# Folding each column group on GpSimd at once: eight short adds a tile instead of two long ones

## The chip, the cores and the metric

The kernel runs on one core of a Trainium2 chip. The metric is the time of one execution on the device in microseconds (us); lower is better. Five engines work side by side and are ordered by semaphores alone: TensorE (PE; its weight loads are listed as PEld), VectorE (DVE), ScalarE (ACT), GpSimd (POOL) and SyncE (SP), which here only issues transfers.

## The reference, cut to what matters

For each of 1024 examples, 32 embedding rows of 32 numbers are gathered, and two "cross" layers combine them. Layer 1 pairs the fields with each other, layer 2 pairs the fields with layer 1's 128 outputs; both are followed by relu, and the sum over the 32 dimensions of the embedding gives 256 features. A small network with 16 dense features on top gives one number per example.

```python
e = jnp.stack([tbl_f[ids[:, f]] for f in range(32)], axis=1)      # (1024, 32, 32)
x0 = prev = e
for W in (filter_0, filter_1):                                    # (1024, 128), (4096, 128)
    z = jnp.einsum('bhd,bmd->bhmd', x0, prev)
    z = z.reshape(b, h * m, d)
    cur = jax.nn.relu(jnp.einsum('bpd,pn->bnd', z, W))
    prev = cur; outs.append(cur)
z = jnp.sum(jnp.concatenate(outs, axis=1), axis=-1)               # (1024, 256)
h = jnp.concatenate([z, dense_ctx], axis=1)
h = jnp.maximum(h @ W_top1 + b_top1, 0.0)
h = jnp.maximum(h @ W_top2 + b_top2, 0.0)
y = h @ W_top3
```

## The kernel before, in words

The batch is cut into 8 batch tiles of 128 examples, and each of those into 8 tiles of 4 embedding dimensions, so there are T = 64 tiles. In a tile a column group is one of its 4 dimensions (`DG = 4`), and the examples lie along the 128 partitions for layer 2.

Layer 2 of a tile has 16 positions (`PAIRS = 16`), four for each column group. At each position TensorE multiplies layer 1's output (`p_hi`, `p_lo`) with the weights of 4 fields into `a_bank` and with those of 4 more fields into `d_bank`, three matmuls of 512 columns each (lines 827 to 829). ScalarE scales the four 128-column blocks of `a_bank` by their field's number of the example (line 432, into `scaled`). VectorE scales those of `d_bank` likewise and adds the two (line 691, into `mixed`), and then counts `d_added` up. Each product has 3 banks of its own on TensorE's side: TensorE waits for `a_scaled` and `d_added` of three positions before. Both engines run extra steps at fixed positions of the tile, written out by hand in constants at the top (layer 1 of the next tile, the turning of the next batch tile, VectorE's `sum_layer2` of the tile before at position 9).

GpSimd adds up what VectorE left. `mixed` is a ring of 8 slots of 512 columns, two column groups long. In GpSimd's `tile(t)`, for each group j, it adds slots 0 and 1 into `pair[0]`, slots 2 and 3 into `pair[1]`, then the two pairs into `a_sum[:, j, :]` (4 fields x 128 columns), and issues one gather of embedding rows for a later batch tile (line 333), as long as there are any: 46 of the 256 are issued ahead of the first tile. At the end of the tile it folds all four groups in one instruction each: 4 x 512 columns to 4 x 256 (the instruction's output has 1024 columns), then to 4 x 128 (512 columns), which is `a_part` for the tile. All adds go through the helper `add`, so all have line 337; the tiles' names tell them apart. `add` counts `pool_summed` up by one, and GpSimd waits on its own count before it reads what it wrote.

Three others use that count. VectorE, before the first position of a group, waits until GpSimd has made the two pair adds of the group two before, so that the ring's slots are free. VectorE's `sum_layer2` (line 663, or 660 for the first tile of a batch tile) waits for the last step of a tile and adds relu of `a_part` to `sum2`; it counts `combined` up, which GpSimd waits for before it writes that half of `a_part` again. ScalarE waits for the last tile's group sums ahead of writing `h2`, which lies in `mixed`.

After the last tile come the folds of the last batch tile and the small network (lines 907 to 928 on TensorE, 540 to 557 on ScalarE, 750 on VectorE), in two halves of 512 examples.

Of the kernel before, what the change touches and what calls it, by code (L numbers as in the profile page):

```python
# [29 lines left out]
N = 128  # L30
P = 128
BT = B // P
DG = 4
TPB = D // DG
T = BT * TPB
# [19 lines left out]
EARLY = 22  # L55
ROLLED_BY_ACT = ((0, 0), (0, 4))
ROLLED_BY_DVE = ((0, 1), (0, 2), (0, 3), (1, 0), (1, 1), (1, 2), (1, 3), (1, 4))
POOL_OPS = 3 * DG + 2
SQUARES = 2

SPLIT_HIGH_AT = ((3, 6), (0, 1, 2, 3, 4, 5, 6, 7))
# [7 lines left out]
def build_cin_tower(nc, dense_t, ids, tables, w0_pairs, w0_swapped, w0_last, w1, wt1, bt1, wt2, bt2, wt3, out):  # L69
    ctx = ExitStack()  # L70
    with ctx:
        def sb(name, shape, dt=F32):
            return ctx.enter_context(nc.sbuf_tensor(name, shape, dt))

        def sem(name):
            return ctx.enter_context(nc.semaphore(name))
# [25 lines left out]
        a_sum = sb("a_sum", [P, DG, HG * N])  # L102
        a_part = sb("a_part", [P, 2, DG, N])
# [114 lines left out]
        pool_summed = sem("pool_summed")  # L218
        combined = sem("combined")
# [11 lines left out]
        def wait(eng, semaphore, value):  # L231

            if value > 0:
                eng.wait_ge(semaphore, value)
# [7 lines left out]
        def pool_steps(t, k):  # L242
            return POOL_OPS * t + k

# [72 lines left out]
        @block.gpsimd  # L317
        def _(pool):
            nc.gpsimd.memset(ident[:, :], 0.0).then_inc(ident_made, 1)
            pool.wait_ge(ident_made, 1)  # L320
            nc.gpsimd.affine_select(out=ident[:, :], in_=ident[:, :], compare_op=ALU.not_equal, fill=1.0,
                                    base=0, pattern=[[-1, P]], channel_multiplier=1).then_inc(ident_made, 1)
            pool.wait_ge(ids_in, 16)

            def gather(n):

                b, f = n // F, n % F
                if f == 0 and b >= 2:
                    pool.wait_ge(e_ready, len(KEEP_AT) * (b - 1))
                    pool.wait_ge(turned, 2 * (b - 1))  # L330
                if f == 0 and b == 2:
                    pool.wait_ge(spread, 2 * (CHUNKS + 1))
                nc.gpsimd.indirect_dma_start(landing[b % 2][:, f, :], None, tables[f], bass.IndirectOffsetOnAxis(  # L333
                    ap=ids_all[:, b, f:f + 1], axis=0)).then_inc(gathered_early if n < EARLY else gathered[b % 2], 16)

            def add(out_, in0, in1):
                nc.gpsimd.tensor_tensor(out_, in0, in1, ALU.add).then_inc(pool_summed, 1)  # L337

            def tile(t):
                for j in range(DG):  # L340
                    ring = HALF * (j % 2)
                    at = 3 * j
                    for half in range(2):
                        pool.wait_ge(d_added, group_no(t, HALF * j + 2 * half + 2))
                        if half == 0:
                            wait(pool, pool_summed, pool_steps(t, at))
                        add(pair[:, half, :], mixed[:, ring + 2 * half, :], mixed[:, ring + 2 * half + 1, :])
                    pool.wait_ge(pool_summed, pool_steps(t, at + 2))
                    add(a_sum[:, j, :], pair[:, 0, :], pair[:, 1, :])
                    if GATHERED_FIRST + DG * t + j < BT * F:  # L350
                        gather(GATHERED_FIRST + DG * t + j)
                pool.wait_ge(pool_summed, pool_steps(t, 3 * DG))
                add(a_sum[:, :, 0:2 * N], a_sum[:, :, 0:2 * N], a_sum[:, :, 2 * N:4 * N])
                pool.wait_ge(pool_summed, pool_steps(t, 3 * DG + 1))
                wait(pool, combined, t - 1)
                add(a_part[:, t % 2, :, :], a_sum[:, :, 0:N], a_sum[:, :, N:2 * N])

            for n in range(GATHERED_FIRST):
                gather(n)
            for t in range(T):  # L360
                tile(t)

        @block.scalar
        def _(act):
# [171 lines left out]
            for half in range(2):  # L536
                cols = slice(half * HALF_B, (half + 1) * HALF_B)
                if half == 1:
                    act.wait_ge(cols_folded, 2 * BT)
                    nc.scalar.activation(feat1h[:, cols], feat1_cols[:, cols], ACT.Copy).then_inc(feat_hi, 1)  # L540
                    features2_high(1)
                for c in range(H1 // P):
                    step += 1
                    act.wait_ge(tower_done, step)
                    product = a_bank[step % 2][:, :, :].rearrange(flat)
                    nc.scalar.activation(h1h[:, c, cols], product, ACT.Relu, bias=bt1_sb[:, c:c + 1])
                    nc.scalar.activation(h1[:, c, cols], product, ACT.Relu,
                                         bias=bt1_sb[:, c:c + 1]).then_inc(tower_out, 1)
                act.wait_ge(pool_summed, pool_steps(T - 1, 3 * DG))
                for c in range(H2 // P):  # L550
                    step += 1
                    act.wait_ge(tower_done, step)
                    nc.scalar.activation(h2[:, c, cols], a_bank[step % 2][:, :, :].rearrange(flat),
                                         ACT.Relu, bias=bt2_sb[:, c:c + 1]).then_inc(tower_out, 1)
                step += 1
                act.wait_ge(tower_done, step)
                nc.scalar.activation(y_sb[:, cols], a_bank[step % 2][0:1, :, :].rearrange(flat),
                                     ACT.Copy).then_inc(tower_out, 1)

        @block.vector  # L560
        def _(dve):
# [93 lines left out]
            def sum_layer2(t):  # L655

                dve.wait_ge(pool_summed, pool_steps(t, POOL_OPS))
                new = a_part[:, t % 2, :, :].rearrange(flat)
# [18 lines left out]
            def tile(t):  # L677
                dve.wait_ge(e_ready, kept(t))
                for at in range(PAIRS):
                    j, g, n = at // HALF, at % HALF, group_no(t, at)  # L680
                    slot = at % (2 * HALF)

                    if g == 0:
                        wait(dve, pool_summed, pool_steps(t, 3 * j - 4) if j >= 2 else
                             pool_steps(t - 1, 3 * j + 8) if t > 0 else 0)
                    dve.wait_ge(d_done, n + 1)
                    dve.wait_ge(a_scaled, n + 1)
                    for h in range(HG):
                        field = j * F + 2 * HG * g + HG + h
                        cols = slice(h * N, (h + 1) * N)  # L690
                        last = nc.vector.scalar_tensor_tensor(  # L691
                            out=mixed[:, slot, cols], in0=d_bank[bank_no(t, at)][:, h, :],
                            scalar=e_ring[:, t % (2 * TPB), field:field + 1], in1=scaled[:, slot, cols],
                            op0=ALU.mult, op1=ALU.add)
                    last.then_inc(d_added, 1)

                    if t == 0 and at == 0:
                        low_product(1, 0)
                    if t + 1 < T:
                        if at in Z_AT and t > 0:  # L700
                            products(t + 1, Z_AT.index(at) + 1)
                        if at == LO3_AT:
                            low_product(t + 1, 3)
                        if at == STACK_AT:
                            stack_low(t + 1)
                        if at == P_LO_AT:
                            low_part(t + 1)
                        if at == SUM1_AT:
                            sum_layer1(t + 1)
                    if t + 2 < T:  # L710
                        if at == Z0_AT:
                            products(t + 2, 0)
                        if at == LO0_AT:
                            low_product(t + 2, 0)
                    if t + 2 >= T and at in SPLIT_LOW_AT[t % 2]:
                        split_low((t % 2) * len(SPLIT_LOW_AT[0]) + SPLIT_LOW_AT[t % 2].index(at))
                    if t + 1 == T and at == FEATURES2_AT:
                        features_low(0, 2)
                    if at == SUM2_AT and t > 0:
                        sum_layer2(t - 1)  # L720
                    if t > 0 and t % TPB == 0 and at in FOLD2_AT:
                        fold_layer2(t // TPB - 1, FOLD2_AT.index(at))
                    if t > TPB and t % TPB == 1 and at in FOLD1_AT:
                        fold_layer1(t // TPB - 1, FOLD1_AT.index(at))
# [246 lines left out]
```

## Time and profile before

| | before |
|---|---|
| median of 3 runs | 1720.62 us (1718.74 to 1721.94) |
| the profiled execution | 1721.52 us |
| its span in the trace | 1719.5 us |
| TensorE matmul, weight load | 97%, 77% of the span |
| VectorE | 90% |
| ScalarE | 82% |
| GpSimd | 87% |

The busy share of an engine is the time in which it worked, over the span. For TensorE's matmuls the ends are modelled, so that neighbouring ones overlap. Idle time of an engine is listed with what ended it ("releaser"). The sum over a group of instructions of one kind is given with the mean of one in ns.

### The profile page before, as it was taken

The page shows a single profiled execution, that of the slowest core. Times are in us where ns is not written, and L with a number is a line of the kernel's source. Part 1 is how long each engine was busy: PE and PEld are TensorE (multiplying, and loading weights), DVE is VectorE, ACT ScalarE, POOL GpSimd, SP SyncE. Part 2 cuts the span into 40 slices and gives each one's busy share as a digit, 9 for nine tenths or more (in the row PEclk, how much of TensorE's full clock was granted, in tenths as well). Part 3 has the DMA queues.
Part 4 walks back from the last instruction along what each step waited for, and adds up shares of the span by engine and source line. Part 5 has one row for each costly group of instructions (what it writes and reads, how often), then busy time and mean ns, then how long its engine had stood idle before and what let it go on. Part 6 is the DMA issues. An engine that isn't in the chain of part 4 may idle for free.

```text
span 1719.5 us, 28370 instructions
## 1 busy us (share of the span) xinstructions
PE 1663.9 (97%) x7072; PEld 1315.5 (77%) x7072; DVE 1546.8 (90%) x4820; ACT 1407.3 (82%) x4605; POOL 1496.5 (87%) x1158
## 2 busy tenths in 40 slices
PE   0999999999999999999999999999999999999998
PEld 0777877877877877787777787787787778778775
DVE  2799989999999999999999999999999999999894
ACT  4788888888878888888888888888888888888894
POOL 7799998999989989999989999999998997787782
PEclk9999999999999999999999999999999999999999
DMA  3311221212211121111221122121211112111100
GB/s 76 80 48 58 55 74 53 65 49 67 65 51 48 65 74 48 60 62 37 83 65 47 52 61 74 47 64 58 64 60 58 49 55 80 45 49 62 58 1 1
DMA packets 66945, 97.52 MB, mean 57 GB/s; under 512 B 8602, under 2 KB 25530, under 8 KB 66779
## 3 DMA queue, kind: packets, MB, share of 16 engines
q1 hardware_dynamic: 58586, 91.49, 15.3%
q0 software_dynamic: 8192, 4.21, 2.9%
q8 instruction: 56, 0.92, 0.2%
q14 instruction: 111, 0.90, 0.1%
HBM read 89.38 MB, written 6.30 MB: 56 GB/s over the span
## 4 chain that ended last, share of the span: by engine, by line
PE 95%; POOL 2%; ACT 2%; issue 1%; DVE 0%; DMA 0%; DVEq 0%; ACTq 0%
PE d_bank L827 14%; PE a_bank L827 13%; PE a_bank L828 13%; PE a_bank L829 13%; PE d_bank L829 13%; PE d_bank L828 13%; PE l_bank L809 6%; POOL landing L333 2%; PE l_bank L813 2%; PE l_bank L814 2%; PE l_bank L815 2%; PE l_bank L818 1%; ACT scaled L432 1%; PE a_bank L921 1%; PE a_bank L910 0%
## 5 line engine op out<-in xcount | busy, mean ns | idle before, releaser
L432 ACT ACTIVATE scaled<-a_bank,e_ring 128x128 f32<-128x128 f32 x4096 | 1168.5, 380 | 242.2 <-PE a_bank L829 235.2
L691 DVE SCALAR_TENSOR_TENSOR mixed<-d_bank,e_ring,scaled 128x128 f32<-128x128 f32 x4096 | 1128.6, 346 | 108.8 <-ACT scaled L432 106.0
L337 POOL TENSOR_TENSOR pair<-mixed 128x512 f32<-128x512 f32 x512 | 660.3, 1304 | 121.6 <-DVE mixed L691 106.8
L827 PE MATMUL a_bank<-w1h,p_hi 128*128 128x512 f32 x1024 | 452.2, 442 | 0.0
L827 PE MATMUL d_bank<-w1h,p_hi 128*128 128x512 f32 x1024 | 402.3, 393 | 4.2 <-DVE mixed L691 4.2
L828 PE MATMUL a_bank<-w1l,p_hi 128*128 128x512 f32 x1024 | 399.8, 390 | 0.0
L829 PE MATMUL a_bank<-w1h,p_lo 128*128 128x512 f32 x1024 | 399.7, 390 | 0.0
L829 PE MATMUL d_bank<-w1h,p_lo 128*128 128x512 f32 x1024 | 399.2, 390 | 0.0
L828 PE MATMUL d_bank<-w1l,p_hi 128*128 128x512 f32 x1024 | 398.9, 390 | 0.0
L337 POOL TENSOR_TENSOR a_sum<-pair 128x512 f32<-128x512 f32 x256 | 343.3, 1341 | 20.1
L333 POOL DMA_INDIRECT landing<-in_tbl,ids_all x256 | 254.4, 994 | 46.8 <-issue 14.9
L828 PEld LDWEIGHTS a_bank<-w1l,p_hi 128*128 128x128 f32 x1024 | 192.6, 188 | 65.2 <-issue 30.3
L827 PEld LDWEIGHTS a_bank<-w1h,p_hi 128*128 128x128 f32 x1024 | 192.4, 188 | 64.9 <-issue 30.4
L827 PEld LDWEIGHTS d_bank<-w1h,p_hi 128*128 128x128 f32 x1024 | 192.2, 188 | 58.2 <-DVE mixed L691 18.1
L829 PEld LDWEIGHTS a_bank<-w1h,p_lo 128*128 128x128 f32 x1024 | 192.1, 188 | 41.8
L829 PEld LDWEIGHTS d_bank<-w1h,p_lo 128*128 128x128 f32 x1024 | 192.2, 188 | 40.3
L828 PEld LDWEIGHTS d_bank<-w1l,p_hi 128*128 128x128 f32 x1024 | 192.2, 188 | 39.5
L337 POOL TENSOR_TENSOR a_sum<-a_sum 128x1024 f32<-128x1024 f32 x64 | 154.8, 2418 | 1.9
L809 PE MATMUL l_bank<-z,w 128*128 128x512 f32 x256 | 130.7, 592 | 0.7 <-issue 0.7
L337 POOL TENSOR_TENSOR a_part<-a_sum 128x512 f32<-128x512 f32 x64 | 83.1, 1298 | 5.0
L610 DVE TENSOR_TENSOR z<-x_bank,xb 128x512 f32<-128x512 f32 x124 | 85.1, 687 | 0.0
L663 DVE SCALAR_TENSOR_TENSOR sum<-a_part,sum 128x512 f32<-128x512 f32 x56 | 65.9, 1177 | 0.0
(135 smaller groups left out, 1092.7 us busy)
## 6 DMA issues: line engine op xcount, KB each, us to landing
xb<-x_rows SPq DMA_DIRECT2D x310, 256.0 KB
landing<-in_tbl,ids_all POOLq DMA_INDIRECT x256, 3.1
x_rows<-x_t SPq DMA_DIRECT2D x32, 128.0 KB
x_rows<-x_t SPq DMA_DIRECT2D x32, 64.0 KB
landing<-in_wt SPq DMA_DIRECT2D x1, 512.0 KB, 6.4
e_ring<-in_wt SPq DMA_DIRECT2D x1, 512.0 KB, 11.3
mixed<-in_w_pairs SPq DMA_DIRECT2D x1, 256.0 KB, 3.3
mixed<-in_w_swapped SPq DMA_DIRECT2D x1, 256.0 KB, 2.9
```

Of the source, the lines that this page charges most:

```text
L333: nc.gpsimd.indirect_dma_start(landing[b % 2][:, f, :], None, tables[f], bass.IndirectOffsetOnAxis(ap=ids_all[:, b, f:f + 1], axis=0)).the ...
L337: nc.gpsimd.tensor_tensor(out_, in0, in1, ALU.add).then_inc(pool_summed, 1)
L432: last = nc.scalar.activation(scaled[:, at % (2 * HALF), h * N:(h + 1) * N], a_bank[bank_no(t, at)][:, h, :], ACT.Copy, scale=e_ring[:, t ...
L610: nc.vector.tensor_tensor(to, one, other, ALU.mult).then_inc(z_ready, 1)
L663: nc.vector.scalar_tensor_tensor(out=sum2[:, :], in0=new, scalar=0.0, in1=sum2[:, :], op0=ALU.max, op1=ALU.add).then_inc(combined, 1)
L691: last = nc.vector.scalar_tensor_tensor(out=mixed[:, slot, cols], in0=d_bank[bank_no(t, at)][:, h, :], scalar=e_ring[:, t % (2 * TPB), fie ...
L809: nc.tensor.matmul(l1_bank[:, :], w0[:, i, :], z[:, i, :], start=first, stop=False)
L813: nc.tensor.matmul(l1_bank[:, :], w0h[:, i, :], z_hi[:, i, :], start=first, stop=False)
L814: nc.tensor.matmul(l1_bank[:, :], w0l[:, i, :], z_hi[:, i, :], start=False, stop=False)
L827: nc.tensor.matmul(o, p_hi[:, par, cols], hi, start=True, stop=False)
L828: nc.tensor.matmul(o, p_hi[:, par, cols], lo, start=False, stop=False)
L829: return nc.tensor.matmul(o, p_lo[:, par, cols], hi, start=False, stop=True)
```

## The change

GpSimd no longer folds at the end of the tile. Right after a group's sum it folds that group's 512 columns to 256 and these to 128, and only then issues the gather. Each new add waits for the one before it. The wait for `combined` stands ahead of the first group's second fold. A tile now has 20 steps of `pool_summed` instead of 14, and the other engines' waits are renumbered; ScalarE's in the tail now waits for the last step of all.

```diff
-POOL_OPS = 3 * DG + 2
+GROUP_OPS = 5
+POOL_OPS = GROUP_OPS * DG
...
             def tile(t):
                 for j in range(DG):
                     ring = HALF * (j % 2)
-                    at = 3 * j
+                    at = GROUP_OPS * j
...
                     pool.wait_ge(pool_summed, pool_steps(t, at + 2))
                     add(a_sum[:, j, :], pair[:, 0, :], pair[:, 1, :])
+                    pool.wait_ge(pool_summed, pool_steps(t, at + 3))
+                    add(a_sum[:, j, 0:2 * N], a_sum[:, j, 0:2 * N], a_sum[:, j, 2 * N:4 * N])
+                    pool.wait_ge(pool_summed, pool_steps(t, at + 4))
+                    if j == 0:
+                        wait(pool, combined, t - 1)
+                    add(a_part[:, t % 2, j, :], a_sum[:, j, 0:N], a_sum[:, j, N:2 * N])
                     if GATHERED_FIRST + DG * t + j < BT * F:
                         gather(GATHERED_FIRST + DG * t + j)
-                pool.wait_ge(pool_summed, pool_steps(t, 3 * DG))
-                add(a_sum[:, :, 0:2 * N], a_sum[:, :, 0:2 * N], a_sum[:, :, 2 * N:4 * N])
-                pool.wait_ge(pool_summed, pool_steps(t, 3 * DG + 1))
-                wait(pool, combined, t - 1)
-                add(a_part[:, t % 2, :, :], a_sum[:, :, 0:N], a_sum[:, :, N:2 * N])
...
-                act.wait_ge(pool_summed, pool_steps(T - 1, 3 * DG))
+                act.wait_ge(pool_summed, pool_steps(T - 1, POOL_OPS))
...
                     if g == 0:
-                        wait(dve, pool_summed, pool_steps(t, 3 * j - 4) if j >= 2 else
-                             pool_steps(t - 1, 3 * j + 8) if t > 0 else 0)
+                        wait(dve, pool_summed, pool_steps(t, GROUP_OPS * (j - 2) + 2) if j >= 2 else
+                             pool_steps(t - 1, GROUP_OPS * (j + 2) + 2) if t > 0 else 0)
```

## Rows read from the trace of the kernel before

**Rows 1.** The page's head: busy time and share of each engine.
```profile
span 1719.5 us, 28370 instructions
PE 1663.9 (97%) x7072; PEld 1315.5 (77%) x7072; DVE 1546.8 (90%) x4820; ACT 1407.3 (82%) x4605; POOL 1496.5 (87%) x1158
```
**Rows 2.** By stretch: PE, PEld, DVE, ACT, POOL busy (instructions); clock, DMA share, GB/s.
```profile
700.00:900.00 200.00, 200.00 (x851) 158.41 (x850) 186.20 (x586) 168.39 (x558) 183.09 (x142) 1.00 0.19 59
```
**Rows 3.** Waits, 100 to 1400 us: who for whom, us in all, times, longest.
```profile
DVE mixed L691 <- ACT scaled L432: 80.9, 143, 1.2
POOL pair L337 <- DVE mixed L691: 44.3, 61, 1.4
...
PEld d_bank L827 <- DVE mixed L691: 12.1, 32, 0.4
```
**Rows 4.** `a_part`, 100 to 1400 us: ns min/median/max, first and last start.
```profile
L337 POOL TENSOR_TENSOR a_part<-a_sum x51: 1283/1292/1302, 115.8 to 1386.9; 128x512 f32<-128x512 f32 x51
L663 DVE SCALAR_TENSOR_TENSOR sum<-a_part,sum x45: 681/1467/1798, 124.9 to 1396.1; 128x512 f32<-128x512 f32 x45
```
**Rows 5.** GpSimd's groups, 100 to 1400 us: busy us, mean ns, idle before.
```profile
L337 POOL TENSOR_TENSOR pair<-mixed 128x512 f32<-128x512 f32 x410 | 525.3, 1297 | 55.5 <-DVE mixed L691 44.3 <-POOL a_part L337 0.4
...
L333 POOL DMA_INDIRECT landing<-in_tbl,ids_all x205 | 204.9, 999 | 30.5 <-POOL a_sum L337 5.2 <-issue 1.2
L337 POOL TENSOR_TENSOR a_sum<-a_sum 128x1024 f32<-128x1024 f32 x51 | 123.1, 2414 | 0.9
L337 POOL TENSOR_TENSOR a_part<-a_sum 128x512 f32<-128x512 f32 x51 | 65.9, 1293 | 4.0
```
**Rows 6.** GpSimd in order of time, end of a tile: start us, us, what.
```profile
713.20 2.54 POOL L337 TENSOR_TENSOR pair<-mixed 128x512 f32<-128x512 f32 x2
...
717.26 0.96 POOL L333 DMA_INDIRECT landing<-in_tbl,ids_all  x1 [0.15 <-POOL a_sum L337]
718.22 1.32 POOL L337 TENSOR_TENSOR pair<-mixed 128x512 f32<-128x512 f32 x1
719.94 1.29 POOL L337 TENSOR_TENSOR pair<-mixed 128x512 f32<-128x512 f32 x1 [0.40 <-DVE mixed L691]
721.32 1.30 POOL L337 TENSOR_TENSOR a_sum<-pair 128x512 f32<-128x512 f32 x1
722.76 0.96 POOL L333 DMA_INDIRECT landing<-in_tbl,ids_all  x1
723.74 2.42 POOL L337 TENSOR_TENSOR a_sum<-a_sum 128x1024 f32<-128x1024 f32 x1
726.24 1.29 POOL L337 TENSOR_TENSOR a_part<-a_sum 128x512 f32<-128x512 f32 x1
727.67 1.29 POOL L337 TENSOR_TENSOR pair<-mixed 128x512 f32<-128x512 f32 x1
```
**Rows 7.** Waits, 1400 to 1670 us, mostly tiles without gathers.
```profile
POOL pair L337 <- DVE mixed L691: 49.4, 41, 2.0
```
**Rows 8.** GpSimd's groups of the whole span: its smallest instructions.
```profile
L321 POOL TENSOR_SCALAR_AFFINE_SELECT ident<-ident 128x128 f32<-128x128 f32 x1 | 0.3, 282 | 0.2 <-POOL ident L319 0.2
...
L959 POOL MEMSET const-uint8-127<- 128x1 uint8 x1 | 0.1, 118 | 0.0
```
**Rows 9.** In order of time, the tail from 1675 us.
```profile
1688.13 2.74 POOL L337 TENSOR_TENSOR a_sum<-a_sum 128x1024 f32<-128x1024 f32 x1
...
1688.99 4.73 DVE L750 TENSOR_TENSOR w1l<-scaled,w1h 128x512 fp32r<-128x512 f32 x3 [0.38 <-ACT scaled L547]
...
1690.95 1.61 POOL L337 TENSOR_TENSOR a_part<-a_sum 128x512 f32<-128x512 f32 x1
...
1693.17 0.50 PE L921 MATMUL a_bank<-w1h,wt2h 128*128 128x512 f32 x1 [0.73 <-DVE w1l L750]
...
1694.94 0.70 ACT L553 ACTIVATE mixed<-a_bank,bt_sb 128x512 f32<-128x512 f32 x1 [2.67 <-PE a_bank L921]
...
1700.24 0.66 PE L836 MATMUL l_bank<-ident,feat_rows 128*128 128x128 f32 x4
```

## The prediction

> **What bounds the kernel now.** I read the page's head first. TensorE is busy 97% of the span, and GpSimd, at 87%, is close to VectorE's 90% [rows 1]. The table by stretch shows that in a 200 us stretch of the middle TensorE never rests, at full granted clock, while GpSimd is busy 183.09 of the 200 us [rows 2]. So TensorE sets the pace, and an edit on GpSimd shows only if GpSimd runs out of room.
>
> How much room has it? The waits of the stretch from 100 to 1400 us answer that better than the busy share. GpSimd waits for VectorE's products 61 times, 44.3 us in all; nobody waits for GpSimd [rows 3]. The tile's period comes from the 51 last folds of this stretch, from 115.8 to 1386.9 us: 1271.1 / 50 = 25.42 us [rows 4]. In 1300 us there are 51.1 tiles, so true waiting is 44.3 / 51.1 = 0.87 us a tile. Two adds of a pair that run without a wait take 2.54 us together where each is reported with about 1.30 [rows 5, 6], so a wait also costs an overlap of some 0.05 us: 61 x 0.05 / 51.1 = 0.06. **GpSimd's room is 0.93 us a tile; it needs 25.42 - 0.93 = 24.49 us.** The rest of its idle time is no room (by [rows 2] it idles 16.9 us in 200, or 2.15 us a tile, of which 0.87 is waiting): it is mostly the gap between an instruction and the next that waits for its result, which every tile pays again.
>
> Gathers hold most of what fills it: 46 are issued ahead, 210 in the tiles, four a tile, at 0.999 us [rows 5]. They end in tile 52. After that GpSimd waits much more (49.4 us in 270 us, [rows 7]), so there the change has ample cover. **52.5 tiles decide.**
>
> **The change, part by part.** Removed from each tile: one add of 4 x 256 columns (2.414 us) and one of 4 x 128 (1.293 us), 3.707 us together [rows 5]. Added: four adds of 256 columns and four of 128. The columns stay 1536 a tile; the instructions become eight instead of two.
>
> No row shows an add of 256 or 128 columns. The rows for 1024 and 512 columns give a line: (2.414 - 1.293) / 512 = 2.19 ns a column, and 1.293 - 512 x 0.00219 = 0.172 us for each instruction. By it the short adds take 0.733 and 0.452 us, and 4 x (0.733 + 0.452) = 4.740 us, **+1.03 us** a tile (six more instructions at 0.172). The bounds: the smallest GpSimd instruction of the trace, a memset of one column, takes 0.118 us, and a one-source instruction of 128 columns takes 0.282 us, as if all of it were fixed [rows 8]; six of them are 0.71 and 1.69 us. I take the line, since it is drawn through the same operation on the same tiles. A gain from shorter instructions is excluded for their sum: even at nothing fixed, columns in proportion cost 1.293 x 3 = 3.879 us, not less than 3.707.
>
> One rule speaks against that price. The Trainium skill (GPSIMD Engine Reference, section 3.1) has 4.497 us for an add of 2048 fp32 columns and some 2.6 cycles a column, which at its 1.2 GHz is 4.437 us and leaves about 0.06 us as fixed; its sum would be +0.36 instead of +1.03. It is a rival below.
>
> **The gaps.** Each new add reads what the add before it wrote and waits for it: 0.08 us between end and start, as between the two folds now (723.74 + 2.42 = 726.16, then 726.24) [rows 6]. Eight of them are 0.64 us. The gap of 0.14 us between a group's sum and the gather moves behind the last fold, and what follows a gather starts 0.02 us or less after it as before [rows 6]. Gone are the 0.08 between the folds and the 0.14 from the last fold to the next tile's pair. **+0.42 us** a tile.
>
> **What moves.** The gather of each group is issued 0.08 + 0.73 + 0.08 + 0.45 = 1.34 us later after its sum; its rows are wanted a batch tile (eight tiles) on, so nothing sees it. In the last group the order gather, 1024, 512 becomes 256, 128, gather, so the sum that VectorE adds in is ready earlier after the last pair, but VectorE reads it at its position 9 of the next tile; free. The wait for VectorE's `combined` of two tiles before moves from the tile's end to its first group. VectorE did that step at position 9 of the tile before, and GpSimd comes here only after position 3 of this one: free. The ring of `mixed` is given back after a group's second pair add, which stands ahead of the folds in both kernels; only the counts are renumbered. No DMA of SyncE is touched.
>
> **The sum.** +1.03 + 0.42 = +1.45 us of GpSimd time a tile against 0.93 of room: **an overrun of 0.52 us a tile, and 52.5 x 0.52 = 27.3 us.** GpSimd then needs 25.94 us a tile, above TensorE's 25.42. What shows it to the others is the ring: VectorE, before a group, waits until GpSimd has read the group two before. A group takes 25.42 / 4 = 6.36 us and the second pair add ends 1.3 us after its data, so GpSimd can fall 5.06 us behind once before anyone waits; then VectorE waits ahead of a group, TensorE runs out of free banks, and the overrun is paid tile by tile. Groups are uneven (some hold the layer-1 matmuls, and a longer tile comes once in eight), so I take 4 us of the 5, with 0 and 5 as its bounds. It is never paid back, as TensorE has no room.
>
> The tail gives a little. Now the last two folds run from 1688.13 to 1692.56 us, 4.43 us; beside them VectorE's three subtractions take 4.73 us together, and TensorE idles 0.73 us ahead of a matmul for one of them [rows 9]. The short ones take 0.73 + 0.08 + 0.45 = 1.26 us, so they are over some 3 us sooner. I take **-1 us**, between 0 and -2: about the idle time of that row. ScalarE's wait for the last GpSimd steps ahead of `h2` costs nothing: it starts at 1694.94, held by TensorE. The second half's transposes start at 1700.24, long after the folds [rows 9].
>
> 27.3 - 4 - 1 = **+22 us.** Against the profiled execution's own 1721.52 us that is 1743.5, against the median of 1720.62 it is 1743: they differ by 0.9 us, which is nothing here. About 0.2% (3.4 us) is what a measurement of this kernel can tell from no change.
>
> **The rivals.**
> GpSimd still fits. For: the fixed cost is an extrapolation, and room and cost differ by only 0.52 us. At 0.08 us per instruction the sum is 0.48 + 0.42 = 0.90, and no overrun is left. By the skill's figure above it is 0.78, and the time would be this one; the rows have 1.293 us for 512 columns where that figure would give 1.17. Against: two rows of this trace would both have to lie off their line. Then only the tail is left: 1719.6 us. Chance 0.10.
>
> Faster, through VectorE. The add of `a_part` into `sum2` takes VectorE 1.467 us in the median and 0.681 at least [rows 4], so something holds it up; TensorE's weight loads wait for VectorE's products 32 times, 12.1 us in all [rows 3]. If short folds free VectorE sooner and half of that comes back, with GpSimd fitting, the time is 1720.6 - 6 - 1 = 1713.6. It decides from the point where GpSimd's addition stays under 0.93 us. Against: the adds that VectorE meets are mostly the pairs, which stay as they are; TensorE's matmuls show no idle time in the middle for those waits [rows 2], and GpSimd must fit first. The Trainium skill (SBUF — State Buffer, "Who interferes with whom") says that a VectorE instruction with two SBUF inputs and a GpSimd instruction that reads SBUF block each other for a whole instruction; the spread from 0.681 to 1.798 us of this add agrees, and shorter folds would be shorter blocks. Chance 0.05.
>
> Dearer than the line. With 0.282 us per instruction, GpSimd's addition is 1.69 + 0.42 = 2.11, the overrun 1.18, and 52.5 x 1.18 - 5 = +57: 1778 us. For: the trace has no short add at all, and with a busier GpSimd VectorE is held up more, and it GpSimd. Against: the line. Chance of over 1770: 0.05.
>
> That the change doesn't do what it says can hardly be: the sums, their columns and the ring's release follow from the counts.
>
> **How the numbers follow.** The forecast has the remaining 0.80. Its low bound is the memset's 0.118 us: 0.71 + 0.42 = 1.13, an overrun of 0.20, 10.5 - 5 - 1 = +4.5, or 1725. The range from 1723 to 1770 leaves out the faster case, most of "fits", and the dearest one: under 0.2. Slower 0.80 + 0.05 = 0.85, same 0.10, faster 0.05.
>
> **What would show it.** GpSimd's groups: 256 columns near 0.73 us, 128 near 0.45, and 0.08 us before each. In the stretch with gathers GpSimd's wait for VectorE vanishes, a new wait of VectorE for GpSimd's `pair` stands in the list of waits, TensorE's waits for `mixed` grow, and the last folds of two tiles lie 25.9 us apart. After the gathers the period is as before. I am wrong if GpSimd still waits for VectorE in the stretch from 100 to 1400 us, or if the short adds take under 0.65 and 0.37 us; and if the added time is spread over the tiles without gathers too, the cause is another.

## The result, and the profile after

The change makes the kernel slower: 1747.44 us (median of 4 runs, 1746.93 to 1749.06) against 1719.68 us (4 runs, 1717.28 to 1721.94), a ratio of 1.0163 with a 95% interval of 1.0146 to 1.0181. That is +27.8 us where +22 was forecast, inside the range. The profiled execution has a span of 1745.6 us.

The page's head, and two groups of the page (busy us, mean ns | idle before):

```profile
span 1745.6 us, 28754 instructions
PE 1690.5 (97%) x7072; PEld 1304.6 (75%) x7072; DVE 1599.5 (92%) x4820; ACT 1410.3 (81%) x4605; POOL 1562.8 (90%) x1542
...
L338 POOL TENSOR_TENSOR a_sum<-a_sum 128x256 f32<-128x256 f32 x256 | 194.1, 758 | 20.1
L338 POOL TENSOR_TENSOR a_part<-a_sum 128x128 f32<-128x128 f32 x256 | 119.8, 468 | 20.1
```

The short adds take 0.758 and 0.468 us in the mean (0.733 and 0.452 forecast), and 20.1 us of idle time before 256 of them is 0.08 us each. GpSimd's busy time grew by 66 us [rows 1], and VectorE's grew too, by 53 us, though not one of its instructions was added. That is the first sign of what the forecast had missed.

The waits from 100 to 1400 us, answering [rows 3]:

```profile
PEld d_bank L829 <- DVE mixed L693: 50.8, 162, 0.8
DVE mixed L693 <- ACT scaled L434: 49.5, 92, 1.0
...
DVE mixed L693 <- POOL pair L338: 2.4, 2, 1.5
...
DVE mixed L693 <- POOL a_sum L338: 1.2, 1, 1.2
```

GpSimd's wait for VectorE (44.3 us before) is gone from the list: GpSimd is full. TensorE's weight loads wait for VectorE 162 times instead of 32. But VectorE hardly ever waits for GpSimd at the ring, 3.6 us in all. What links the two engines then? The uses of `a_part` in the same stretch, answering [rows 4] (ns min/median/max, first and last start):

```profile
L338 POOL TENSOR_TENSOR a_part<-a_sum x200: 453/462/471, 101.7 to 1393.7; 128x128 f32<-128x128 f32 x100
L665 DVE SCALAR_TENSOR_TENSOR sum<-a_part,sum x44: 680/2685/2751, 125.3 to 1395.7; 128x512 f32<-128x512 f32 x44
```

The first row gives the period: 199 steps at four a tile, 1292.0 x 4 / 199 = 25.97 us (25.42 before, 25.94 forecast for GpSimd). The second shows VectorE's one two-input add a tile at 2.685 us in the median instead of 1.467, with a least of 0.680. VectorE loses 2 us in nearly every tile **inside** an instruction, and no list of waits has a row for it.

GpSimd's groups in the same stretch, answering [rows 5], to which the account of the prediction below comes back:

```profile
L338 POOL TENSOR_TENSOR a_sum<-pair 128x512 f32<-128x512 f32 x201 | 274.3, 1365 | 15.8
L334 POOL DMA_INDIRECT landing<-in_tbl,ids_all x200 | 191.8, 959 | 31.9 <-POOL a_part L338 3.4 <-issue 2.4
L338 POOL TENSOR_TENSOR a_sum<-a_sum 128x256 f32<-128x256 f32 x201 | 151.0, 751 | 15.8
```

In order of time (start us, us), GpSimd first, then VectorE:

```profile
745.78 2.55 POOL L338 TENSOR_TENSOR pair<-mixed 128x512 f32<-128x512 f32 x2
748.41 1.64 POOL L338 TENSOR_TENSOR a_sum<-pair 128x512 f32<-128x512 f32 x1
750.13 0.74 POOL L338 TENSOR_TENSOR a_sum<-a_sum 128x256 f32<-128x256 f32 x1
...
746.23 2.66 DVE L665 SCALAR_TENSOR_TENSOR sum<-a_part,sum 128x512 f32<-128x512 f32 x1
748.82 2.15 DVE L693 SCALAR_TENSOR_TENSOR mixed<-d_bank,e_ring,scaled 128x128 f32<-128x128 f32 x8
```

VectorE's add starts 0.45 us into two pair adds that follow each other without a gap, and ends at 748.89, 0.56 us after they do (748.33), a little less than its own length of 0.68. GpSimd's group sum meets it there and takes 1.64 us instead of 1.30. The Trainium skill (SBUF — State Buffer, "Who interferes with whom") says that a two-input VectorE instruction and a GpSimd instruction that reads SBUF exclude each other, the second blocked for the whole instruction. The trace agrees that one waits for the other, but here the block lasted over two GpSimd instructions back to back, and the measurement decides.

### The profile page after: what moved, and what is told of

The parts are those of the page before. It is cut to its first block, busy times and chain, and to the rows that moved or that the text cites. A ratio compares the mean times of both kernels' runs of the same rounds, so it can differ in the third digit from the quotient of the medians.

```text
span 1745.6 us, 28754 instructions
## 1 busy us (share of the span) xinstructions
PE 1690.5 (97%) x7072; PEld 1304.6 (75%) x7072; DVE 1599.5 (92%) x4820; ACT 1410.3 (81%) x4605; POOL 1562.8 (90%) x1542
## 4 chain that ended last, share of the span: by engine, by line
PE 93%; DVE 3%; POOL 2%; ACT 1%; issue 1%; DMA 0%; DVEq 0%; ACTq 0%
PE d_bank L829 14%; PE a_bank L829 13%; PE d_bank L831 13%; PE a_bank L830 13%; PE a_bank L831 13%; PE d_bank L830 13%; PE l_bank L811 6%; DVE mixed L693 2%; POOL landing L334 2%; PE l_bank L815 2%; PE l_bank L816 2%; PE l_bank L817 2%; PE l_bank L820 1%; PE a_bank L923 1%; ACT scaled L434 1%
## 5 line engine op out<-in xcount | busy, mean ns | idle before, releaser
L829 PE MATMUL d_bank<-w1h,p_hi 128*128 128x512 f32 x1024 | 415.1, 405 | 4.1 <-DVE mixed L693 4.1
L338 POOL TENSOR_TENSOR a_sum<-pair 128x512 f32<-128x512 f32 x256 | 346.2, 1352 | 20.1
L334 POOL DMA_INDIRECT landing<-in_tbl,ids_all x256 | 245.9, 960 | 49.2 <-issue 16.1
L338 POOL TENSOR_TENSOR a_sum<-a_sum 128x256 f32<-128x256 f32 x256 | 194.1, 758 | 20.1
L338 POOL TENSOR_TENSOR a_part<-a_sum 128x128 f32<-128x128 f32 x256 | 119.8, 468 | 20.1
L665 DVE SCALAR_TENSOR_TENSOR sum<-a_part,sum 128x512 f32<-128x512 f32 x56 | 121.1, 2162 | 0.0
```

What stands on the lines that cost most here:

```text
L665: nc.vector.scalar_tensor_tensor(out=sum2[:, :], in0=new, scalar=0.0, in1=sum2[:, :], op0=ALU.max, op1=ALU.add).then_inc(combined, 1)
L829: nc.tensor.matmul(o, p_hi[:, par, cols], hi, start=True, stop=False)
```

## The experiments

All twelve ran with runs of the kernel before beside them: 1719.59 us in the median beside the first four of the table, 1718.69 beside the next four and 1720.26 beside the last four. Two kernels from different fours are best compared by their ratios. "Period" is the mean distance of GpSimd's last folds (or `a_part` adds) from 100 to 1400 us, worked out as above. "Free" kernels are explained where they come.

| kernel | us | ratio to before, 95% interval | period us |
|---|---|---|---|
| a_unlocked | 1731.35 | 1.0063 (1.0046 to 1.0080) | 25.70 |
| b_unlocked | 1722.73 | 1.0015 (1.0005 to 1.0025) | 25.44 |
| a_cut_pair | 1731.34 | 1.0065 (1.0048 to 1.0082) | 25.62 |
| a_interleaved | 1748.10 | 1.0164 (1.0146 to 1.0183) | 25.96 |
| a_interleaved_free | 1717.32 | 0.9993 (0.9984 to 1.0002) | 25.34 |
| b_free | 1719.27 | 1.0007 (0.9997 to 1.0016) | 25.36 |
| a_cut_pair_free | 1718.62 | 1.0001 (0.9992 to 1.0011) | 25.35 |
| a_free | 1745.36 | 1.0158 (1.0141 to 1.0174) | 25.92 |
| a_two_groups | 1723.35 | 1.0016 (1.0007 to 1.0026) | 25.48 |
| a_two_groups_free | 1717.62 | 0.9985 (0.9976 to 0.9994) | 25.35 |
| a_unlocked_free | 1729.69 | 1.0057 (1.0041 to 1.0072) | 25.63 |
| a_sum2_at_13 | 1770.49 | 1.0293 (1.0277 to 1.0308) | 26.28 |

**Is the blocked add the cause, or GpSimd's own time?** `a_unlocked` and `b_unlocked` give the add a PSUM input, on the changed kernel and on the kernel before. The add moves with it, from behind position 9's last product to just ahead of it:

```diff
+                        if h == HG - 1 and at == SUM2_AT and t > 0:
+                            sum_layer2(t - 1, d_bank[bank_no(t, at)][:, :, :].rearrange(flat))
...
+                    nc.vector.scalar_tensor_tensor(out=sum2[:, :], in0=new, scalar=0.0, in1=bank_,
+                                                   op0=ALU.max, op1=ALU.add).then_inc(combined, 1)
```

> The changed kernel, where in each tile the add of a_part into sum2 takes d_bank (PSUM) as its second input in place of sum2, just ahead of the last product of position 9, so that it has one SBUF input; the layer-2 sums of this kernel are therefore not the reference's. Theory 1 (GpSimd's own 25.9 us a tile is the bound, whatever holds VectorE back): GpSimd still never waits for VectorE, the period stays 25.9 us, the add takes 0.7 us instead of 2.7, VectorE now waits for GpSimd's pair at the ring, and the time is 1740 to 1748 us. Theory 2 (the longer block of VectorE's two-input add, 2.7 us instead of 1.5 in the median, is itself the cause): the block is gone, so the period returns to 25.4 and the time to about 1720 us.

> The same edit on the kernel before (its layer-2 sums are likewise not the reference's): what the block of VectorE's add cost there. Theory 1: TensorE sets the pace, so 1715 to 1721 us, with TensorE's weight loads waiting less than 12.1 us for VectorE. Theory 2, by which VectorE's block is what moves the time: the add's 1.5 us fall to 0.7, and the time falls by 10 us or more, below 1710 us.

Three rows of `a_unlocked`, from its waits, GpSimd's groups and its uses of `a_part`:

```profile
DVE mixed L699 <- POOL pair L338: 46.7, 45, 1.6
```
```profile
L338 POOL TENSOR_TENSOR a_sum<-pair 128x512 f32<-128x512 f32 x203 | 263.6, 1298 | 15.9
```
```profile
L663 DVE SCALAR_TENSOR_TENSOR sum<-a_part,d_bank x51: 673/677/680, 100.2 to 1380.6; 128x512 f32<-128x512 f32 x51
```

Neither theory alone: 1731.35 us lies between them. The add falls to 0.677 us in every tile, and now the ring's wait of the forecast appears, 46.7 us. So 16 us of the change's 27.8 went with the blocks (1747.4 - 1731.4), and the rest stays with GpSimd's own time, felt through the ring. Most of the 16 is GpSimd's, which the blocks slow too: its group sums take 1.298 us in the mean instead of 1.365, four a tile, its period is 25.70 us instead of 25.97, and 52.5 x 0.27 = 14 us. `b_unlocked` missed both windows: it is 3 us slower than before where up to 5 us of gain were expected. As the same edit costs 3 us there, the 16 us may be too small by about as much. In its profile the layer-2 fold of 256 columns takes 1.936 us in the mean (1.127 before), so part of the block moved to another instruction; the rest is open.

**Does a little less GpSimd work bring the time back?** `a_cut_pair`:

```diff
+                        cut = 1 if t > 0 and j == 0 and half == 1 else HG * N
+                        add(pair[:, half, 0:cut], mixed[:, ring + 2 * half, 0:cut], mixed[:, ring + 2 * half + 1, 0:cut])
```

> The changed kernel, where from the second tile on the second pair add of the first group is cut from 512 columns to one, so that three of four fields' products of that group are partly left out; all short folds, their waits and VectorE's two-input add stay. It takes about 1.12 us of GpSimd time out of each tile. Theory 1: GpSimd needs 25.9 - 1.1 = 24.8 us, less than TensorE's 25.4, and the time returns to 1718 to 1722 us. Theory 2 (the shape and order of the short folds, not GpSimd's total, cost the time): it stays above 1740 us.

1731.34 us, in neither window. GpSimd waits for VectorE again (34.3 us), and VectorE's add of `a_part` takes 0.819 us in the median. By the starts of the last fold of each tile, six of the eight tiles of a batch tile take 24.8 to 25.7 us, and the other two 27.6 and 26.4. In those VectorE folds the batch tile, and three of its folds are long (0.656, 1.127 and 0.496 us in the mean in the kernel before):

```profile
L677 DVE TENSOR_TENSOR feat_rows<-fold 128x128 f32<-128x128 f32 x6 | 11.2, 1873 | 0.0
L673 DVE TENSOR_TENSOR fold<-sum 128x256 f32<-128x256 f32 x6 | 10.8, 1803 | 0.0
L650 DVE TENSOR_TENSOR fold<-sum 128x256 f32<-128x256 f32 x6 | 10.4, 1738 | 0.0
```

**Are the gaps worth removing?** `a_interleaved` issues each fold one group late, between adds that don't depend on it (the last group's two stay at the tile's end, one behind the other):

```diff
                         add(pair[:, half, :], mixed[:, ring + 2 * half, :], mixed[:, ring + 2 * half + 1, :])
+                    if j:
+                        pool.wait_ge(pool_summed, pool_steps(t, base))
+                        fold1(j - 1)
                     pool.wait_ge(pool_summed, pool_steps(t, base + 2))
                     add(a_sum[:, j, :], pair[:, 0, :], pair[:, 1, :])
+                    if j:
+                        pool.wait_ge(pool_summed, pool_steps(t, base + 3))
+                        if j == 1:
+                            wait(pool, combined, t - 1)
+                        fold2(t, j - 1)
...
```

> The same eight short folds, but the fold to 256 columns of a group is issued between the next group's pair adds and their sum, and the fold to 128 after that sum, so that hardly an add waits for the instruction just ahead of it. The fixed cost of 0.17 us for each instruction stays, the gaps of 0.08 us go, for the folds and for the group sum. Theory 1, with fixed cost and gaps apart as in the prediction: GpSimd needs 24.5 + 1.0 - 4 x 0.13 = 25.0 us a tile, less than 25.4, and the time is 1717 to 1722 us. If the gaps don't go, or are no real part of the cost, 1735 to 1748 us.

The gaps did go, and GpSimd waited for VectorE 54.8 us in the stretch, so it had room again; still 1748.10 us. Its timeline shows where the time went, GpSimd first, then VectorE, then TensorE:

```profile
508.11 2.54 POOL L338 TENSOR_TENSOR pair<-mixed 128x512 f32<-128x512 f32 x2
510.60 0.85 POOL L338 TENSOR_TENSOR a_sum<-a_sum 128x256 f32<-128x256 f32 x1
511.42 1.27 POOL L338 TENSOR_TENSOR a_sum<-pair 128x512 f32<-128x512 f32 x1
...
508.22 2.63 DVE L666 TENSOR_TENSOR feat<-fold 128x128 f32<-128x128 f32 x1
510.78 2.20 DVE L668 COPY sum<-zeros 128x512 f32<-128x512 f32 x1
...
514.78 0.80 PE L833 MATMUL l_bank<-z_stack,w_stack 96*128 96x512 f32 x1 [2.47 <-DVE z_stack L638]
515.38 0.63 PE L842 MATMUL a_bank<-w1h,p_hi 128*128 128x512 f32 x1
```

Two VectorE instructions of the batch tile's fold, 128 columns and a copy of zeros, take 2.63 and 2.20 us, each beside adds that leave no gap. The same two in the kernel before, and here, 100 to 1400 us:

```profile
L651 DVE TENSOR_TENSOR feat<-fold 128x128 f32<-128x128 f32 x6 | 2.0, 335 | 0.0
L653 DVE COPY sum<-zeros 128x512 f32<-128x512 f32 x6 | 2.5, 414 | 0.0
```
```profile
L666 DVE TENSOR_TENSOR feat<-fold 128x128 f32<-128x128 f32 x6 | 15.8, 2632 | 0.0
L668 DVE COPY sum<-zeros 128x512 f32<-128x512 f32 x6 | 13.2, 2195 | 0.0
```

They stand in a row, so TensorE runs dry for 2.47 us, and comes back slower. Counted by tiles, six of eight take 25.1 to 25.8 us, and the two with the folds 27.6 and 27.7 to 28.9. The table by stretch of this kernel (PE, PEld, DVE, ACT, POOL, then the granted clock):

```profile
505.00:511.00 6.00, 6.00 (x24) 4.26 (x23) 6.00 (x14) 4.52 (x14) 5.76 (x6) 1.00 0.02 3
...
514.50:520.00 5.50, 5.22 (x16) 4.19 (x17) 4.44 (x15) 2.69 (x9) 2.01 (x2) 0.69 0.22 56
520.00:526.00 6.00, 6.00 (x28) 4.97 (x27) 5.78 (x19) 5.66 (x20) 5.57 (x7) 1.00 0.31 104
```

The mean granted clock is 0.69 for 5.5 us behind the idle stretch, so part of it ran at 1.2 GHz, and 1.00 after.

**Are the batch tile's folds that cause?** The "free" kernels fold with one reduction that reads one SBUF input, and clear with a memset that reads none:

```diff
-                    nc.vector.tensor_tensor(feat1[:, bass.ds(b, 1), :].rearrange(flat), fold1[:, 0:P],
-                                            fold1[:, P:2 * P], ALU.add).then_inc(cols_folded, 1)
-                    nc.vector.tensor_copy(sum1[:, bass.ds(at, C)], zeros[:, :]).then_inc(sum1_cleared, 1)
+                    nc.vector.tensor_reduce(feat1[:, b, :], sum1[:, at:at + C].rearrange("p (j n) -> p n j", n=P),
+                                            axis=mybir.AxisListType.X, op=ALU.add).then_inc(cols_folded, 1)
+                    dve.wait_ge(cols_folded, 2 * b + 2)
+                    nc.vector.memset(sum1[:, at:at + C], 0.0).then_inc(sum1_cleared, 1)
```

(The same reduction for layer 2; the first step of each fold is now a memset of one column.)

> The kernel with interleaved folds, where VectorE's batch-tile folds read one SBUF input: one reduction over the four column groups in place of two adds for each layer, and a memset in place of the copy of zeros. In the run without this, ordinary tiles had a period of 25.15 us, but VectorE's fold of 128 columns took 2.63 us and its copy 2.20 behind GpSimd's adds, twice or so in each batch tile, and TensorE stood for 3.08 us. Theory 1 (the GpSimd instructions that follow each other without a gap keep a two-input or copying VectorE instruction out, and that is the whole loss): the folds fall to their own 0.3 to 0.6 us, the stalls at tiles 8 and 9 of each batch tile go, and the time is 1714 to 1722 us. Theory 2 (the loss at the batch tiles has another cause, such as the gathers or the loads): 1738 to 1748 us.

> The same edit of VectorE's folds on the kernel before. Its folds took 0.56 to 0.95 us in the mean where 0.28 to 0.42 is their least. Theory 1: a gain of 0 to 4 us, 1716 to 1720 us, as little is lost there. Theory 2: no change, 1718 to 1721 us.

> The changed kernel with the one pair add of each tile cut to one column (that part of the group's products is left out) and with VectorE's folds on one input as above. The run without the latter had ordinary tiles of 25.15 us but 28.1 us for the first tile of a batch tile, and 1731 us. Theory 1 (GpSimd's load decides ordinary tiles, blocked folds the rest): 1716 to 1722 us. Theory 2: still 1729 to 1733 us.

> The changed kernel with only VectorE's folds on one input. GpSimd is still full in every tile (25.9 us), and VectorE's add of a_part is still blocked in each. Theory 1: the folds are no part of the loss here, since GpSimd is behind in every tile anyway: 1743 to 1748 us. Theory 2, by which the folds at the batch tiles make a share of the loss in the changed kernel too: 1735 us or less.

All four came out as theory 1 said. `a_interleaved` goes by this edit alone from 1.0164 to 0.9993 of the kernel before, which is about 29 us, and its two long tiles take 26.0 and 25.0 us; `a_cut_pair` goes down by 12 us. The kernel before does not move by what can be told, nor does the changed kernel (1.0163 and 1.0158), as GpSimd is behind in every tile there. VectorE's groups of `a_interleaved_free`, 100 to 1400 us:

```profile
L677 DVE SCALAR_TENSOR_TENSOR sum<-a_part,sum 128x512 f32<-128x512 f32 x45 | 35.7, 794 | 0.0
...
L686 DVE TENSOR_REDUCE feat_rows<-sum 128x128 f32<-128x512 f32 x6 | 6.4, 1069 | 0.0
L664 DVE TENSOR_REDUCE feat<-sum 128x128 f32<-128x512 f32 x6 | 6.3, 1054 | 0.0
...
L667 DVE MEMSET sum<- 128x512 f32 x6 | 2.9, 485 | 1.0 <-DVE feat L664 1.0
```

A reduction of 512 columns takes 1.05 to 1.07 us here, the memset 0.485, and in `a_free`, where GpSimd is full, 1.04 to 1.06 and 0.485. This kernel has all eight short adds of the change and is no slower than the kernel before. Eight short adds are thus affordable; the order and the blocks they make are what counts.

**Four adds instead of eight.** `a_two_groups` folds after every second group:

```diff
+                    if j % 2:
+                        two = slice(j - 1, j + 1)
+                        pool.wait_ge(pool_summed, pool_steps(t, at + 3))
+                        add(a_sum[:, two, 0:2 * N], a_sum[:, two, 0:2 * N], a_sum[:, two, 2 * N:4 * N])
+                        pool.wait_ge(pool_summed, pool_steps(t, at + 4))
+                        if j == 1:
+                            wait(pool, combined, t - 1)
+                        add(a_part[:, t % 2, two, :], a_sum[:, two, 0:N], a_sum[:, two, N:2 * N])
```

> The changed kernel, but with the folds after every second group, two groups at once (512 and 256 columns, four fold adds a tile instead of eight). By the prediction's prices two instructions at 0.17 us and 0.12 us of gaps more than before, 0.46 us a tile, well under the room of 0.93. Theory 1 (GpSimd's room decides): 1717 to 1723 us, with GpSimd still waiting for VectorE and VectorE's add of a_part under 2 us. If adding instructions costs time whether or not there is room: about 1728 us, a third of the way.

> The same with VectorE's folds on one SBUF input. Theory 1: what is lost at the batch tiles goes as well and GpSimd ends sooner in the tail: 1715 to 1719 us, and perhaps below the kernel before by the bound of what can be told. Otherwise as the run beside it.

1723.35 us, 0.35 above the window: GpSimd has room (it waits 25.9 us for VectorE), and the batch tile's `feat<-fold` takes 2.600 us, as in `a_interleaved`. With free folds it is 1717.62 us, 0.9985 of the kernel before (0.9976 to 0.9994). It is the only version whose interval lies below the kernel before, by 2.6 us, 0.15%.

**What is left without any block.**

> The changed kernel with both: VectorE's add of a_part takes d_bank as its second input (so its layer-2 sums are not the reference's), and its folds read one SBUF input. What is left is GpSimd's own time, felt through the ring of mixed alone. By the run with the first edit alone GpSimd needs 25.70 us a tile of its own, against 25.35 us that the other engines need when nothing is blocked. Theory 1: 52.5 x (25.70 - 25.35) - 5 = 13 us above the 1717 us of the free kernels, 1727 to 1732 us, and VectorE's waits for GpSimd's pair stay near 45 us. If blocked folds made part of the 1731 us of the run with the first edit: 1720 to 1726 us.

1729.69 us, with 44.3 us of VectorE's waits for GpSimd's pair, and a period of 25.63 us, as theory 1 said. Against the 1717.5 us of the free kernels with room, GpSimd's own overrun costs 12 us.

**Another place for the add.** `a_sum2_at_13` changes two constants:

```diff
-P_AT, P_LO_AT, SUM1_AT, BASE_AT, SUM2_AT = 11, 11, 12, 13, 9
-FOLD1_AT, FOLD2_AT = (6, 7), (10, 14)
+P_AT, P_LO_AT, SUM1_AT, BASE_AT, SUM2_AT = 11, 11, 12, 13, 13
+FOLD1_AT, FOLD2_AT = (6, 7), (14, 15)
```

> The changed kernel with VectorE's add of a_part at position 13 of the tile instead of 9 (and the layer-2 folds of a batch tile at 14 and 15). Theory 1 (GpSimd is full, and VectorE drifts against it until its add meets the start of two pair adds, whatever the position): the add takes 2.5 to 2.75 us again, the period is 25.9 us, and the time is 1744 to 1749 us. Theory 2 (the long block comes from position 9's place against GpSimd's order): the add's duration is another, and the time is under 1738 us.

Both theories missed: 1770.49 us, with an add of only 1.09 us in the median. By tiles, six of the eight of a batch tile mostly take 25.9 us as in the changed kernel, and the two with VectorE's batch-tile folds 27.3 each where the changed kernel has 25.9 and 26.1. Those folds are blocked here (0.334 and 0.718 us in the mean in the changed kernel):

```profile
L653 DVE TENSOR_TENSOR feat<-fold 128x128 f32<-128x128 f32 x6 | 15.4, 2563 | 0.0
L672 DVE TENSOR_TENSOR fold<-sum 128x256 f32<-128x256 f32 x6 | 10.9, 1812 | 0.0
```

That is some 2.5 us a batch tile, 15 of the 23 us that this kernel is slower than the changed one. The 25.9 us of the six say something too: GpSimd never waits in most of them (none of its waits stands between 740 and 890 us), so with VectorE's add at 0.7 to 1.1 us it needs as long as beside an add of 2.7. What the add costs GpSimd a tile does not hang on how long VectorE itself is held. The tiles without gathers tell the rest. The `a_part` adds of this kernel, then of the changed kernel, both from 1460 to 1700 us:

```profile
L338 POOL TENSOR_TENSOR a_part<-a_sum x37: 453/460/1322, 1460.5 to 1693.0; 128x128 f32<-128x128 f32 x37
```
```profile
L338 POOL TENSOR_TENSOR a_part<-a_sum x38: 454/462/1322, 1461.3 to 1694.5; 128x128 f32<-128x128 f32 x38
```

From first to last start it is 232.5 x 4 / 36 = 25.83 us a tile against 233.2 x 4 / 37 = 25.21: the new place, where VectorE has two extra steps one behind the other, costs 0.6 us a tile even where GpSimd has room. So this was no clean test of whether the blocks adjust themselves. That they do in the changed kernel (VectorE gains on a full GpSimd until its add meets the start of two pair adds, and loses there just what it had gained) is argued from the steady 2.685 us, not shown.

## Why the prediction was right, and which step of it was not

- **The price of the short adds**: right within 0.12. In the stretch they take 0.751 and 0.462 us against 0.733 and 0.452: 4 x 1.213 - 3.707 = +1.15 us for +1.03. The rival by the figures of the Trainium skill (GPSIMD Engine Reference, section 3.1) fell: it needed 0.06 us an instruction, and the difference of the two rows is (0.751 - 0.462) / 128 = 2.26 ns a column, which leaves 0.751 - 256 x 0.00226 = 0.17.
- **The gaps**: right, 0.08 us each.
- **Two small terms put at nothing**: the gathers became shorter, 0.959 us for 0.999, -0.16 us a tile, and the group sums longer, 1.365 for 1.344, +0.08. With them the addition is 1.15 - 0.16 + 0.08 + 0.42 = +1.49 us a tile for +1.45.
- **GpSimd's need**: 25.97 us measured, 25.94 forecast. The 24.49 us read as its need in the kernel before had blocks in it: by `b_unlocked`'s waits (57.7 us, 68 times) it is 25.44 - 1.13 - 0.07 = 24.24 without the block of VectorE's add, an estimate made as the prediction's was. The 25.97 has blocks in it too, and is 25.70 without. So the addition is 1.48 us with the blocks and 1.46 without, and it was luck that the blocks, which the prediction did not count, cost GpSimd as much after the change (0.27 us) as before it (0.25).
- **What shows it to the others**: this step failed. I had the ring of `mixed`: VectorE waits ahead of a group once GpSimd is 5 us behind. VectorE waited 3.6 us there in 1300. It was held inside its add of `a_part` instead, blocked for 2 us in nearly every tile by GpSimd's back-to-back pair adds. With that block gone the ring takes over, 46.7 us of waits. The pace was GpSimd's in either case: 52.5 x (25.97 - 25.42) - 1 = +27.9 us with the blocks, for the +27.8 measured, and 12 us over the free kernels without them.
- **The lead of 4 us** was hardly gained, since the ring was not what held VectorE. With the 0.03 us by which GpSimd's need was above the forecast (52.5 x 0.03 = 1.6) and 0.2 in the tail, it is the 5.8 us by which the time came above the +22. That the lead was lost because the block held VectorE first is argued from the waits, not shown.
- **The tail**: as forecast, by one execution of each. From VectorE's last product to the end of the span it is 1719.5 - 1685.3 = 34.2 us before and 1745.6 - 1712.2 = 33.4 after, -0.8 for -1.
- **The "longer tile once in eight"** was taken from TensorE's work. It was in part VectorE's blocked folds: the long tile takes 27.1 us in four of the first six batch tiles of the kernel before (25.9 and 26.0 in the others) and 26.0 to 26.3 with the folds free, where the others take about 25.3, and the mean period falls from 25.42 to 25.36 us.
- **The rival by way of VectorE** had the right instruction (the add of `a_part`) and the wrong sign: I took shorter folds for shorter blocks, but the long blocks come from the pair adds, and a full GpSimd has two of them in a row where VectorE's add comes.
- **After the gathers** the period is 25.21 us, as before, as forecast: the kernel before has (1638.4 - 1436.9) / 8 = 25.19.

## What to carry to other kernels

An engine that is 87% busy and waits for itself between steps may have under 1 us of room in 25: count the time in which it waits for others, not its idle time, before splitting its instructions; each extra one cost 0.17 us and a gap of 0.08. Then look for links between engines that are not semaphores: the same instruction with a least of 0.68 us and a median of 1.47 was in the profile of before, and was the link. Giving such an instruction an input in PSUM, or a reduction or a memset in its place, can be worth more than the work removed. One SBUF input alone is no safe sign, as the next section shows. A gap in GpSimd's stream where the instruction comes was not tried.

## What the runs showed of the hardware that was not expected

- A VectorE instruction with two SBUF inputs was held over two GpSimd adds that followed each other without a gap (2.66 us for an add of 0.68), not over one. The fold of 128 columns went the same way: 0.335 us in the kernel before, 2.632 in `a_interleaved`, and 2.600 in `a_two_groups`, whose folds keep their gaps. Where the next adds followed without a gap too, in `a_interleaved`, the next VectorE instruction was held as well.
- That one was the copy of zeros, one input and both operands in SBUF (0.414 to 2.195 us in the mean). The first sum of a batch tile (`tensor_scalar`, one SBUF input) was held too: 0.416 us at its least, 2.084 in the median over the whole changed kernel.
- A reduction of one input and a memset were not: 1.04 to 1.08 and 0.485 us in each of the free kernels.
- GpSimd's two-input add follows a line: 2.414 us for 1024 columns, 1.293 for 512, 0.74 for 256 and 0.462 for 128 where nothing blocks it.
- One idle stretch of TensorE of 2.47 us was followed by a mean granted clock of 0.69 over 5.5 us, so part of it at 1.2 GHz.
